# Three key units into the turns, and two of four convolutions summed on VectorE

**Profiler page.** How to read it: one execution, slowest core, us unless ns; L and a number is a source line. 1 busy time by engine, 2 the same in 40 slices (tenths; PEclk the granted TensorE clock), 3 DMA queues, 4 the chain that set the end, 5 groups by cost and what they waited for, 6 DMA issues and landing times.

```text
span 1956.5 us, 26110 instructions
## 1 busy us (share of the span) xinstructions
PE 1832.6 (94%) x8350; PEld 1170.8 (60%) x8383; DVE 1186.0 (61%) x1519; ACT 1091.9 (56%) x2451; POOL 242.0 (12%) x193
## 2 busy tenths in 40 slices
PE   6899889999999999999999999999898999988889
PEld 3455444667776466767654667676565767744443
DVE  3899726987776579777746987775462010114542
ACT  4676425866666367656635866665445455445340
POOL 1002110110001011000010200000013010105105
PEclk8899979999999989999999999999999999999999
DMA  5265220323231213322311223232224233302435
GB/s 162 93 195 181 85 77 24 97 82 95 75 102 50 71 49 87 91 86 81 97 60 34 87 86 91 84 93 89 84 91 103 65 86 75 81 22 76 135 116 169
DMA packets 114133, 176.28 MB, mean 90 GB/s; under 512 B 12416, under 2 KB 65664, under 8 KB 113552
## 3 DMA queue, kind: packets, MB, share of 16 engines
q1 hardware_dynamic: 99408, 158.58, 25.7%
q0 software_dynamic: 13840, 15.21, 3.8%
q10 hardware_dynamic: 816, 1.57, 0.3%
HBM read 146.76 MB, written 34.87 MB: 93 GB/s over the span
## 4 chain that ended last, share of the span: by engine, by line
PE 70%; DVE 13%; issue 7%; ACT 6%; POOL 2%; DMA 1%; SPq 1%; ACTq 0%; DVEq 0%; POOLq 0%
PE ps L1881 23%; PE px L1881 17%; PE pp L1881 14%; PE pd L1881 5%; PE po L1881 5%; DVE arena L1427 3%; DVE arena L1419 2%; PE pp L2233 1%; PE ps L2080 1%; ACT hbuf L1195 1%; DVE ln_st L1448 1%; ACT arena L937 1%; DVE arena L1438 1%; PE pd L2204 1%; PE po L2204 1%
## 5 line engine op out<-in xcount | busy, mean ns | idle before, releaser
L1427 DVE TENSOR_TENSOR_SCAN arena<-arena 128x512 f32<-128x512 f32 x256 | 292.2, 1203 | 4.3 <-ACT arena L937 3.6
L1195 ACT ACTIVATE hbuf<-ps,shift,rms_k 128x512 f32<-128x512 f32 x256 | 198.6, 777 | 123.9 <-PE ps L1881 117.9
L1881 PE MATMUL ps<-qkT 128*128 128x512 f32 x512 | 252.0, 603 | 6.4 <-ACT hbuf L1195 2.8
L1881 PE MATMUL pp<-wq,xnT 128*128 128x256 f32 x1024 | 233.6, 382 | 0.0
L1881 PEld LDWEIGHTS pp<-wq,xnT 128*128 128x128 f32 x1024 | 191.6, 192 | 24.0
L785 POOL TENSOR_TENSOR rms<-ssv,minus_half 128x4 f32<-128x4 f32 x64 | 78.6, 1228 | 824.1 <-ACT ssv L1171 824.0
L937 ACT ACTIVATE arena<-arena,a_neg 128x512 f32<-128x512 f32 x256 | 163.7, 722 | 0.0
L1881 PEld LDWEIGHTS po<-v_ext,hbuf 128*128 128x128 f32 x768 | 105.9, 191 | 61.2 <-issue 61.2
L1881 PEld LDWEIGHTS ps<-qkT 128*128 128x128 f32 x512 | 82.5, 191 | 84.5 <-ACT hbuf L1195 58.8
L1419 DVE TENSOR_TENSOR arena<-arena,bc 128x2048 f32<-128x2048 f32 x56 | 126.4, 2288 | 6.1 <-issue 5.0
L1881 PE MATMUL px<-wo,oT 128*128 128x512 f32 x256 | 121.8, 596 | 5.9 <-issue 5.9
(11 more groups left out here) (336 smaller groups left out, 3066.0 us busy)
## 6 DMA issues: line engine op xcount, KB each, us to landing
bc<-bc_dram SPq DMA_DIRECT2D x56, 512.0 KB, 5.4
wo<-in_Wo SPq DMA_DIRECT2D x32, 512.0 KB, 3.6
wq<-in_Wq SPq DMA_DIRECT2D x32, 512.0 KB, 3.5
qkT<-kt_dram SPq DMA_DIRECT2D x32, 512.0 KB, 4.4
hbuf<-in_w SPq DMA_DIRECT2D x8, 1024.0 KB, 9.8
wv<-in_Wv SPq DMA_DIRECT2D x32, 256.0 KB, 2.8
wk<-in_Wk SPq DMA_DIRECT2D x25, 256.0 KB, 2.8
kt_dram<-xnT SPq DMA_DIRECT2D x10, 512.0 KB, 2.8
```

The source lines that it names most:

```text
L1195: nc.scalar.activation(pT[:, h, k], ps[s_use % 2][:], ACT.Exp, bias=shift[:, 0:1], scale=rms_k[:, bass.ds(G * (GH * NT) + (h * NT + k), 1) ...
L1427: V.tensor_tensor_scan(hb[i][:, e], dA[i][:, e], hb[i][:, e], 0.0, ALU.mult, ALU.add).then_inc(scan_done[i], 1)
L1881: return nc.tensor.matmul(out, lhsT, rhs, start=first, stop=last, **kw)
```

**Timings so far.**

- median of 3 runs: 1957.9 us (1956.48 to 1959.08)
- profiled execution: 1958.31 us, its span 1956.5 us
- PE (TensorE) busy: 1832.6 us, 94% of the span
- PEld (weight loads): 1170.8 us, 60%
- DVE (VectorE): 1186.0 us, 61%
- ACT (ScalarE): 1091.9 us, 56%
- POOL (GpSimd): 242.0 us, 12%
- mean granted TensorE clock: 0.97
- chain that ended last: PE 70%, DVE 13%, issue 7%, ACT 6%

**Task.**

```python
x = einsum('ed,bld->bel', in_proj_w, ctx)                 # DI = 512 channels
xc = depthwise_conv(pad(x, 3 left), conv_w)               # DC = 4 taps a channel
u = silu(xc + conv_b)
x_dbl = einsum('ke,bel->bkl', x_proj_w, u)                # dt_lo (16), B (16), C (16)
delta = softplus(einsum('er,brl->bel', dt_proj_w, dt_lo) + dt_proj_b)
state = state * exp(delta_t * A) + (delta_t * u_t) * B_t  # 16 states a channel, L = 512 steps
y = (state . C_t + D * u) * silu(layernorm(x))            # z is the normalized x
...
k = rmsnorm(ctx @ Wk) * gk                                # per head of 128; a unit is 2 heads of a batch
```

**Modification.**

- `U_TURN` goes from 2 to 3: each of turns 0 to 2 makes three key units, the first stage 15 in place of 18. The first stage goes through the batches in the order 1, 2, 0, two units ahead of the rounds, two in each of five rounds and one in each of three; none is left behind the rounds. The added unit of a turn (`kt(1)`) stands inside `ffn1(0)`, its squares' sums around `ffn2(0)`.
- Two of the four convolutions are summed by VectorE (`taps`: one multiplication and three multiply-adds of 128 x 512 each) into `hb[0]`, and `summed_silu` reads them there: channels 2 and 3 in the first scan, channels 0 and 1 in a turn, after the input's quantization. GpSimd builds half of the diagonals.
- In a turn with a scan, the transposes for the residual (`scan_end`) stand ahead of the input projection (`scan_a`).
- In the first scan the absolute value of the softplus is taken four times from the projection's banks, each ahead of its eviction, in place of one pass over 128 x 2048; the layernorm of the gate moves behind the first two ternary tiles; the magnitude sums (`w_sums`) of the third weight tile go ahead of the first key units' evictions, and the first key unit's matmuls ahead of the ternary ones.

The diff, cut to its core:

```diff
@@ -58,12 +58,13 @@


 RING = {"F1": "px", "F2": "px", "W": "px", "POST": "px", "TERN": "px",
-        "A": "py", "CV": "py", "XQ": "py", "B": "py", "F2T": "py", "C": "py", "AP": "py"}
-SEG_SIZE = {"A": 2, "XQ": 4, "F1": 4, "B": 2, "F2T": 4, "F2": 1, "C": 4, "AP": 4, "W": NG * (2 + GH), "POST": 4, "TERN": 5 * TC}
-CV_PARTS = [(0, 3), (3, EC)]
-ORDER = [("A", 0), ("POST", 0), ("A", 1), ("CV", 0), ("XQ", 0), ("F1", 0), ("CV", 1), ("F1", 1), ("B", 0), ("F2T", 0), ("F1", 2),
+        "A": "py", "CV": "py", "CF": "py", "XQ": "py", "B": "py", "F2T": "py", "C": "py", "AP": "py"}
+SEG_SIZE = {"A": 2, "CF": 2, "XQ": 4, "F1": 4, "B": 2, "F2T": 4, "F2": 1, "C": 4, "AP": 4, "W": NG * (2 + GH), "POST": 4, "TERN": 5 * TC}
+CV_PARTS = [(0, 2), (2, EC)]
+EARLY_E = CV_PARTS[0][1]
+ORDER = [("POST", 0), ("A", 0), ("A", 1), ("CV", 1), ("XQ", 0), ("F1", 0), ("F1", 1), ("B", 0), ("F2T", 0), ("F1", 2),
          ("F2", 0), ("C", 0), ("F2T", 1), ("F1", 3), ("F2", 1), ("F2T", 2), ("F2", 2), ("F2T", 3), ("F2", 3), ("AP", 0), ("W", 0)]
-FIRST = [("A", 0), ("A", 1), ("CV", 0), ("CV", 1), ("B", 0), ("C", 0), ("TERN", 0)]
+FIRST = [("A", 0), ("A", 1), ("CF", 0), ("B", 0), ("C", 0), ("TERN", 0)]
...
@@ -85,7 +86,7 @@


 U_ALL = B * NG
-U_TURN = 2
+U_TURN = 3
 G_FIRST = NG - U_TURN
 U_FIRST = G_FIRST * (B - 1)
...
@@ -215,6 +216,7 @@
         k_stage_turn = [xnT[:, 0:GH, :], xnT[:, GH:2 * GH, :]]
         k_stage_late = qT
         k_sq_turn = qraw.rearrange("p t w -> p (t w)").rearrange("p (h q) -> p h q", h=GH)
+        k_sq_next = qk_raw[:, 1].rearrange("p t w -> p (t w)").rearrange("p (h q) -> p h q", h=GH)
...
@@ -455,9 +459,24 @@

             return (U_TURN if scan else NG) - 1

+        def squares_of(scan, i):
+
+            return (k_sq_next if i == 1 else k_sq_turn) if scan or i == 0 else k_sq_first
...
@@ -477,16 +496,23 @@
         block = ctx.enter_context(nc.Block())
         dram = t

+        FIRST_BATCHES = (1, 2, 0)
+
         def first_unit(n):

-            return n, n // G_FIRST * NG + n % G_FIRST
-
-        U_EARLY, U_LATE = 2, U_FIRST - 2
+            return n, FIRST_BATCHES[n // G_FIRST] * NG + n % G_FIRST
+
+        def stored_by(end, parity):
+
+            return 16 * ((end + 1 - parity) // 2)
+
+        U_EARLY = 2
+        R_TWO = U_FIRST - U_EARLY - TC

         def round_units(r):

-            first = U_EARLY + 2 * r - max(0, r - TC + 2)
-            return range(first, min(first + (2 if r < TC - 2 else 1), U_LATE))
+            first = U_EARLY + r + min(r, R_TWO)
+            return range(first, first + (2 if r < R_TWO else 1))

...
@@ -605,7 +631,7 @@
                 _, G = first_unit(n)
                 ends = n % G_FIRST == G_FIRST - 1
                 k_dma(n, G, 0, k_stage_first[n % 2], G_FIRST if n == U_FIRST - 1 else (n + 1) % G_FIRST,
-                      (G // NG + 1) % (B - 1) if ends else None)
+                      FIRST_BATCHES[n // G_FIRST + 1] if ends and n < U_FIRST - 1 else None)
...
@@ -618,10 +644,8 @@
                 if r + 4 < TC:
                     sp.wait_ge(stage_used[r % 2], r // 2 + 2)
                     w_stage(r + 4, r % 2, 2)
-            for n in range(U_LATE, U_FIRST):
-                first_dma(n)
             for i in range(2):
-                sp.wait_ge(k_stored[i], 16 * (U_FIRST // 2))
+                sp.wait_ge(k_stored[i], stored_by(U_FIRST, i))
             wo_load(0)
             w_load("q", 0)
...
@@ -630,16 +654,18 @@
                 count = U_TURN if scan else NG
                 def unit_dma(i, stage):
                     n, G = unit_at(b, i)
-                    g_next = (G_FIRST + 1 if i == 0 else 0 if b == B - 2 else G_FIRST) if scan else None
+                    g_next = (G_FIRST + i + 1 if i + 1 < U_TURN else 0 if b == B - 2 else G_FIRST) if scan else None
                     k_dma(n, G, b * NG, stage, g_next)

-                for i in range(count - 1):
-                    unit_dma(i, k_stage_turn[i % 2])
+                unit_dma(0, k_stage_turn[0])
                 if scan:
                     bc_store(b + 1, turn_)
+                for i in range(1, count - 1):
+                    unit_dma(i, k_stage_turn[i % 2])

                 if not scan:
-                    sp.wait_ge(k_stored[0], 16 * (units_before(b) // 2 + 1))
+                    first = units_before(b)
+                    sp.wait_ge(k_stored[first % 2], stored_by(first + 1, first % 2))
                 _, full, _, n = at(turn_, ("F2T", NT - 1), 3)
                 sp.wait_ge(full, n)
...
@@ -765,9 +791,11 @@
                 else:
                     for i in range(GH):
                         pool.wait_ge(hc_done[i], s * NG + 1)
-                taps = conv_w[:].rearrange("p e (k o) -> p (e k) o", o=1)
-                nc.gpsimd.tensor_tensor(diag, ident[:].rearrange("p (o m) -> p o m", o=1).broadcast_to((P, EC * DC, P)),
-                                        taps.broadcast_to((P, EC * DC, P)), ALU.mult).then_inc(diag_done, 1)
+                e = 0 if s == 0 else CV_PARTS[1][0]
+                taps = conv_w[:, e:e + 2].rearrange("p e (k o) -> p (e k) o", o=1)
+                n = 2 * DC
+                nc.gpsimd.tensor_tensor(diag[:, e * DC:e * DC + n], ident[:].rearrange("p (o m) -> p o m", o=1).broadcast_to((P, n, P)),
+                                        taps.broadcast_to((P, n, P)), ALU.mult).then_inc(diag_done, 1)

             diagonals(0)
...
@@ -904,6 +937,8 @@
                 for e in range(EC):
                     bank, full, drained, n = at(turn_, ("C", 0), e)
                     act.wait_ge(full, n)
+                    if s == 0:
+                        nc.scalar.activation(hb[0][:, e], bank, ACT.Abs, bias=dt_b[:, e:e + 1]).then_inc(sp_abs, 1)
                     nc.scalar.activation(delta[:, e], bank, ACT.Identity, bias=dt_b[:, e:e + 1]).then_inc(drained, 1)

             def softplus_abs(turn_):
@@ -913,7 +948,10 @@

             def softplus_exp(s):

-                act.wait_ge(sp_act, 3 * s + 1)
+                if s == 0:
+                    act.wait_ge(sp_abs, EC)
+                else:
+                    act.wait_ge(sp_act, 3 * s + 1)
...
@@ -1015,12 +1053,12 @@
                 scan_a(0, before_turns, part_)
             act.wait_ge(const_in, 16 * 17)
             tern(w_sums, 0)
-            scan_silu(0, before_turns, range(*CV_PARTS[0]))
             tern(w_sums, 1)
-            scan_silu(0, before_turns, range(*CV_PARTS[1]))
+            for e in range(2):
+                scan_silu(0, before_turns, range(e, e + 1))
+                summed_silu(0, range(2 + e, 3 + e))
             scan_b(0, before_turns)
             scan_c(0, before_turns)
-            softplus_abs(before_turns)
             softplus_exp(0)
             nc.scalar.activation(a_neg[:], a_neg[:], ACT.Exp).then_inc(a_exp, 1)
             softplus_ln(0)
@@ -1030,6 +1068,7 @@
             tern(w_out, 1, range(4))
             decay(0, 0, 1)
             d_times_u(0)
+            tern(w_sums, 2)
             for n in range(U_EARLY):
                 first_out(n)
                 for h in range(GH):
@@ -1037,7 +1076,7 @@

             for r in range(TC):
                 units = round_units(r)
-                if r + 2 < TC:
+                if 0 < r < TC - 2:
                     tern(w_sums, r + 2)
                 first_out(units[0])
...
@@ -1057,10 +1096,6 @@
                 if r == TC - 2:
                     gate_silu(0, 0)
             ctx_load(1)
-            for n in range(U_LATE, U_FIRST):
-                first_out(n)
-                for h in range(GH):
-                    first_sums_out(n, h)
             for i in range(GH):
                 act.wait_ge(hc_done[i], TC + 1)
             k_out(unit_at(0, 0)[0], 0, k_stage_turn[0], k_sq_turn)
...
@@ -1093,7 +1128,7 @@
                     scan_a(b + 1, turn_, 0)
                     kss_out(0, 1)
                     scan_a(b + 1, turn_, 1)
-                    scan_silu(b + 1, turn_, range(0, 3))
+                    scan_silu(b + 1, turn_, range(*CV_PARTS[1]))
                 else:
                     kss_out(0, 1)
                     for i in range(1, 4):
@@ -1104,7 +1139,8 @@
                 for k in range(NT):
                     rounded(("XQ", 0), k, xqT[:, :, k * P:(k + 1) * P])
                 if scan:
-                    scan_silu(b + 1, turn_, range(3, 4))
+                    kt_out(1)
+                    summed_silu(b + 1, range(EARLY_E))
                 else:
                     kss_out(3, 1)
                 gelu(0)
@@ -1118,13 +1154,11 @@
                     kss_out(4, 1)
                     kt_out(5)
                 hq_out(0)
-                if not scan:
-                    kss_out(5, 0)
+                kss_out(1 if scan else 5, 0)
                 gelu(2)
+                kss_out(1 if scan else 5, 1)
                 if scan:
                     scan_c(b + 1, turn_)
-                else:
-                    kss_out(5, 1)
                 hq_out(1)
                 if not scan:
...
```

(139 more changed lines are left out.)

2 lines of the change are left out of this document (1 added, 1 removed).

**Outcome.** Run time went down by 1.8%.

The changed kernel takes 1924.1 us (median of 4 runs, 1923.15 to 1925.68); the kernel before took 1958.5 us beside it (4 runs). The ratio is 0.9818, with a 95% interval of 0.9803 to 0.9834: 34.4 us, or 1.8%, faster. The forecast was 1918 us.

The account below looks back on a forecast made before the run. The prediction took VectorE to bind the rounds and TensorE the start of the turns. Head 7, end of the first stage 19.6, clock 6 and turns 7.5 sum to 40 us, so about 1918 us, range 1907 to 1931.

Parts of the forecast that it names:

- The head gives 7 us, and the rounds, bound by VectorE, shift with it: First-stage head: two convolutions moved to VectorE and the folded magnitude pass gain about 7 us, shifting everything behind it.
- The end of the first stage gives 19.6 us and the clock 6: Behind the rounds: two leftover key units and the context reload go, 19.6 us; without holes the clock returns about 6.
- Putting the residual first saves only the one convolution, 3.5 us, as TensorE binds that piece: Start of a turn: TensorE, not VectorE, binds, so the residual's earlier place saves just one convolution, 3.5 us.
- The turns give 2.5 us net each: Three turns: one convolution saved, another exchanged for a 3.68 us key unit, sums partly in holes; 7.5 us in all.
- The strongest way to the other side: Taps and ScalarE work delay quantization, 12 us a turn; head gains nothing, 19.6 lost: about 1970 us; slower 0.03.

**Why the prediction was right in its sum, and wrong in some of its terms.**

The forecast was 1918 us (1907 to 1931); 1924.1 was measured. Direction and range held. Of the 40 us forecast 34.4 came, but not where they were forecast. Below, the mark of a turn is one fixed piece of its attention groups, the same in both kernels. By the two profiled executions 28.4 us were won up to turn 0's mark, where the terms give about 35; 7.5 in turns 1 and 2, where they give 5, and 3.7 of these 7.5 were luck; and 2.0 were lost behind, where nothing was forecast.

**The main cause of the outcome.** In the turns TensorE sets the time, and the change takes two convolutions, 7.0 us, off it in each of the three turns that hold a scan, and two more off it in the first stage. With all of them put back alone the kernel took 1943.9 us, 19.8 more, so they are more than half of the 34.4. They pay only because the transposes for the residual were moved ahead of the input projection: with that undone alone it took 1946.6 us, 22.5 more, since VectorE's layernorm and quantization then bind. With either undone, turn 1's mark came 368.8 or 368.9 us after turn 0's, in place of 361.9.

The second cause lies between the rounds and turn 0. Before, two leftover key units and the start of the turn kept VectorE from the residual for 39.11 us; now it is 3.03. No run put the two units back there; the nearest had one unit behind the last round's sums, and the residual came 10.2 us later. The transposes' place takes part in it too: with them late again VectorE waited 10.83 us there.

Against this stands the third key unit. With it turn 1 was 6.5 us longer, 5.5 by the unit's own records (matmuls 3.60, sums twice 0.95), the rest not told apart from a slightly lower clock. Made with two units a turn, the last one behind the last round's sums, the kernel took 1921.0 us, no more than with three. So the three units in the turns are no gain in themselves: they buy the free end of the first stage and pay about as much for it.

**The head gives 7 us, and the rounds, bound by VectorE, shift with it.** This step failed. The scan's first round did start 4.2 us earlier (57.44 to 53.20), but the gating behind the last round started 2.3 us later (238.44 to 240.76): a term of +7 was -2.3. Of the missing 9.3 us, 2.8 are shown by a run, and most of the others can be read in the trace.

- The head gave 4.2 in place of 7. The projection to B and C started 5.5 us earlier, but took 5.31 in place of 3.62 us, behind a hole of 3.80 us. TensorE waited there for ScalarE, which had the magnitude sums of the second weight tile (19.27 to 21.7) put ahead of the convolutions' evictions, another order that was given no price. No run undid that.
- These 4.2 us were then lost in the first two rounds. The change also put the first key unit's matmuls and the magnitude sums of the third tile ahead, again without a price. TensorE stood 9.09 us in wait for ScalarE, the granted clock was 0.50 from 60 to 75 us, the decays came late and VectorE waited 11.81 us. With this order put back alone the kernel took 1921.6 us and the gating started at 238.00, 2.8 us earlier.
- Even then only 0.4 us of the head's gain reached the gating. VectorE waits ahead of the second round in every one of the three: 8.07 us for the magnitude sums before, 11.10 for them with the old order, 11.81 for the decays in the changed kernel. Starting the first round 4 us sooner mostly made that wait longer.

That VectorE was busy for 139.96 of 142 us in the rounds was true, but this window began behind the gap: from 75 to 90 us it had been busy only 6.60 of 15 us even before. The first two rounds hung on ScalarE and TensorE, and a shift ahead of them was not bound to pass through.

**The end of the first stage gives 19.6 us and the clock 6.** Right in mechanism. From the gating to the first hidden matmul of turn 0 it was 57.2 us (238.44 to 295.67) and is 25.2 (240.76 to 265.92), 32 us less, where the prediction had 19.6 + 6 for it and 3.5 for the convolution, 29.1. One part of the reason given was wrong: the reload of the context was no cause of its own. With the old order of the batches, and so the reload, put back alone the kernel took 1924.9 us and nobody waited for the load. Before, TensorE waited 3.99 us for it because the leftover units had held its tile.

**Putting the residual first saves only the one convolution, 3.5 us, as TensorE binds that piece.** Right as a sum (from the turn's first key unit to the first hidden matmul 31.40 us fell to 27.28, 4.1), wrong as a cause. TensorE bound it before; with one convolution less and the old order VectorE binds it. With the residual late TensorE stood 3.96 us in wait for VectorE's quantized input, and the piece took 32.0 us: the convolution taken off it was worth nothing there. The new order is a condition of the gain, not a side matter.

**The turns give 2.5 us net each.** Right in sign, too high where it can be read cleanly. Turn 2 gave 1.1 us (362.87 to 361.81), in spite of the 7 us of convolutions; the third unit took most of it, and the clock was lower too (over 110 us at the start of turn 2 0.98 was granted before and 0.95 after). The 6.4 us of turn 1 hold a windfall of 3.7: before, the sums and the query projection there ran partly at half clock and took 12.56 us, and 8.85 after. The 2.0 us lost behind turn 2's mark stand where the two programs do the same work. One key unit of turn 3, eight matmuls, took 7.50 us after and 5.43 before (3.92 with the convolutions put back), with the same waits ahead of it, so it was the clock; why it fell just there is open.

**The strongest way to the other side** was that the taps hold up the hidden evictions, 12 us a turn. They do not: with the residual first VectorE still idles 1.52 us before them. With the residual late they stand right ahead of the first of them, and VectorE idles 2.32 us before the next. The figure of 1970 us for this way does not follow from its terms either: 36 us in the turns, 7 at the head and 19.6 at the end of the first stage, added to 1918, make about 1981.

**What to carry to other kernels.**

Work taken off the binding engine pays only as far as the next engine's chain beside it: here two convolutions were taken off TensorE and VectorE's chain was started earlier, and undoing either one cost some 7 us a turn. That this is the whole gain of the pair is an estimate: a turn of before without the half clock (362.9 us) and the third unit's records (5.5) make 368.4, and with either one undone it was 368.8 or 368.9. A reordering that fills one hole of an engine can open another where that work used to stand: look for what will be left between two waits. Before a gain at the head is carried through a stage "bound by one engine", check each of its first rounds for idle time of that engine. And before a median is read as the price of an edit, compare the parts of the program that the edit did not touch: here 25.4 us were lost up to turn 2's mark, 6.6 came back behind it, where both kernels do the same work, and most of these were the clock.

**What the runs showed of the hardware.**

The same instructions cost more or less by the granted clock, in places that no change touched. Timeline of before, the 32 query matmuls of the first group in turn 1 and in turn 2:

```profile
723.02 9.49 PE L1881 MATMUL pp<-wq,xnT 128*128 128x256 f32 x32
...
1087.28 7.15 PE L1881 MATMUL pp<-wq,xnT 128*128 128x256 f32 x32
```

The stretches they stand in, of before (us, PE, PEld, DVE, ACT and POOL busy, PEclk, DMA share, GB/s):

```profile
719.00:733.00 14.00, 14.00 (x57) 12.43 (x56) 11.90 (x7) 7.09 (x20) 4.89 (x2) 0.69 0.22 73
1083.00:1097.00 14.00, 13.49 (x77) 12.05 (x78) 13.76 (x10) 10.11 (x34) 6.51 (x3) 1.00 0.43 148
```

TensorE was busy in all of the first stretch and still had 0.69 of its clock, between the levels of 1.2 and 2.4 GHz in the mean; both times it had waited 1.91 us for VectorE a few us before. With the sums in front, this made one turn 3.6 to 3.7 us longer than its twin, as much as a convolution. It stood in turn 1 in before and in turn 2 in the kernel with two key units a turn, and is missing in after. The kernel with the convolutions back and two key units a turn took 1932 us twice, at a mean granted clock of 0.981, and 1947 us twice, at 0.970 and 0.971. The Trainium skill's page "TensorE: Matmul & The Clock Gate", section "Part 1: The HAM clock gate (the "warmup" mystery)", says that activity releases the throttle and that the same kernel can show a different number of slow matmuls from run to run. The runs agree: the same stream gets either, between turns of one execution and between executions of one kernel.

Beside an instruction of GpSimd, a VectorE instruction on a single column lasted until that one's end. Timelines of before:

```profile
12.91 3.61 POOL L769 TENSOR_TENSOR bc<-ident,conv_w 128x2048 f32<-128x2048 f32 x1 [11.75 <-DMA gains<-in_gk]
13.05 3.48 DVE L1362 SCALAR_TENSOR_TENSOR gains<-kgain 128x1 f32<-128x1 f32 x1
```

and after:

```profile
13.00 1.90 POOL L797 TENSOR_TENSOR bc<-ident,conv_w 128x1024 f32<-128x1024 f32 x1 [11.84 <-DMA gains<-in_gk]
13.14 1.77 DVE L1397 SCALAR_TENSOR_TENSOR gains<-kgain 128x1 f32<-128x1 f32 x1
```

With half the diagonals GpSimd's 3.61 us became 1.90 and VectorE's 3.48 became 1.77; both end together each time (16.52 and 16.53, 14.90 and 14.91). VectorE's instruction of the same size just ahead of it took 0.16 us. The Trainium skill's page "GPSIMD Engine Reference", section "1. Specifications", says that GpSimd's SBUF interfaces are shared with VectorE, with contention for instructions that have two SBUF inputs; this instruction has two, and the trace agrees.
